# Second attention of an adaLN mixture-of-experts kernel: gate, output bias and residual moved into the projection's PSUM sum, copied out by ScalarE

## The chip, the cores and the metric

The kernel runs on one core of a Trainium2 chip. A core has TensorE (PE, matrix products into the accumulation memory PSUM), VectorE (DVE), ScalarE (ACT) and GpSimd (POOL), each with a queue of its own that is worked through in order, and SyncE (SP), which here only starts transfers. The engines meet through semaphores. The metric is the device time of one execution in microseconds (us). The kernel before takes 430.59 us, the median of three runs (430.04 to 430.75).

## The reference, cut to what matters

The program is two transformer layers over x of 8 batches x 256 tokens x 128 channels, all float32. Each layer is an attention and then a mixture of 8 experts, and each half of a layer is gated by a row vector of its batch. The change lies in the attention of the second layer:

```
# per batch: sa, ca, ga, sb, cb, gb are rows of 128, made from the condition vector
h = _layernorm(x) * (1 + ca) + sa
qkv = h @ W_qkv.T + b_qkv                       # 16 heads of 8 channels
# the tokens of a batch fall into 4 blocks of 64; each head attends inside its block
attn = softmax(scaling * q k^T);  o = attn @ v
x = x + ga * (o @ W_out.T + b_out)              # <- the line that the change rewrites
h = _layernorm(x) * (1 + cb) + sb
probs = softmax(h @ Wr + br)                    # top 2 of 8 experts with a capacity
```

What comes after needs `probs` of all tokens at once: a search over all 2048 tokens for the threshold of each expert, then the expert networks.

## The kernel before, in words

The program is five blocks, one queue each, written out by hand. Within the second attention each block runs one loop over turns `st`, and turn `st` works on several batches at once. VectorE in turn `st` takes the row maxima and subtracts them for batch st-2 (`lmax_`, `lsub_`), normalises the attention output of batch st-3 (`lnorm_`, once for each of its two tiles of 128 tokens), makes the second layer norm of batch st-4 (`z2_`) and the first layer norm of batch st (`layer_stats`, `z_`), and copies the expert logits of batch st-5 out of PSUM (`lg_`). A unit `u` is one tile of 128 tokens, two of them to a batch.

The way of one unit through the end of the attention is this. TensorE transposes the normalised head outputs `o_blk` (`lo`, matmul line L957 with input o_blk); ScalarE copies the transpose to `oT` (`lo_`, L905); TensorE multiplies by `w_outT` (`proj`, L1254) into bank 7; VectorE multiplies the product by the gate `ga` into `att` (L1775) and adds it to x (L1778), both in `x_local`; then it takes the statistics of the two tiles (`layer_stats`, L1338 to L1343), GpSimd raises the variance to the power -1/2 (`pow_`, L496), and VectorE writes z2 (L1351), from which TensorE and ScalarE make h2T (L787) and TensorE the logits (`logits`, L1055). The gated bias `bo_ga` = ga * bo_row lies ready in the rows of the first layer's gate; GpSimd adds it to x once for each batch (`x_bias`, L642). GpSimd also adds the last experts' output of the first layer to x for batches 2 to 7 (`x_experts`, L633 to L635), masks k (`km_`, L622) and writes h (`h2_`, L613 and L614).

In a turn TensorE does, in this order: scores of batch st-2 (L1217, input arena,qk), `lo` of the even unit of batch st-3, two transposes of z, the product with v of the odd unit (L1237), `proj` of the even unit, k and q (L1195), the transposes `lback` of the odd unit (L957 with o_raw), v (L1205), the eight transposes of the even probabilities (L957 with prob), `lo` of the odd unit, the eight of the odd ones, L1237 for the next batch's even unit, logits of batch st-5, `proj` of the odd unit, and `lback`. ScalarE does lo_, hT (L751), o_raw (L898), qk (L866), two exponentials (L884), h2T, the copy of the transposed probabilities (L891), lo_, the second such copy, o_raw, and v_grp (L879). Turns 10 to 13 (B+2 to B+5) only finish what is begun. `values_top2` turns exponentials of the logits into routing values, half of the tokens in turn 10 and the other half behind the loop; `search(1)` begins behind that.

## Time and profile before

| | |
|---|---|
| median of three runs | 430.59 us (430.04 to 430.75) |
| the profiled execution | 429.41 us, of which the span from its first to its last instruction is 427.7 us |
| busy share of the span | PE 72%, DVE 70%, POOL 49%, ACT 41% |
| mean granted TensorE clock | 0.876 of full speed |
| second attention, first batch's scores to the last batch's | 207.5 to 284.9 us of the span |
| its end, to the last logits | 284.9 to 309.7 us |

Busy time is the time in which an engine executes. A value in brackets at a row's end is the time for which the engine was idle before that row, and what ended the idle time. A count such as x2 after an instruction merges neighbouring ones. For a float32 product the trace has two records, for a float32 transpose one.

### The profile page before, as it was taken

The page shows a single profiled execution, that of the slowest core. Times are in us where ns is not written, and L with a number is a line of the kernel's source. Part 1 is how long each engine was busy: PE and PEld are TensorE (multiplying, and loading weights), DVE is VectorE, ACT ScalarE, POOL GpSimd, SP SyncE. Part 2 cuts the span into 40 slices and gives each one's busy share as a digit, 9 for nine tenths or more (in the row PEclk, how much of TensorE's full clock was granted, in tenths as well). Part 3 has the DMA queues.
Part 4 walks back from the last instruction along what each step waited for, and adds up shares of the span by engine and source line. Part 5 has one row for each costly group of instructions (what it writes and reads, how often), then busy time and mean ns, then how long its engine had stood idle before and what let it go on. Part 6 is the DMA issues. An engine that isn't in the chain of part 4 may idle for free.

```text
span 427.7 us, 7766 instructions
## 1 busy us (share of the span) xinstructions
PE 306.6 (72%) x2485; PEld 219.9 (51%) x2485; DVE 299.6 (70%) x1294; ACT 176.5 (41%) x382; POOL 207.6 (49%) x325
## 2 busy tenths in 40 slices
PE   3878771149999999429787887786401299999866
PEld 2667651025576776314565566564300156787754
DVE  2589768787966535487678988878488799793224
ACT  2567622330334555631476666655113302433402
POOL 3346446002767777553746664432340016677760
PEclk9999965558999999958999999999655589999989
DMA  5276679770112555677910010650100001111137
GB/s 157 73 274 248 221 263 323 231 186 11 49 49 55 168 158 172 187 216 228 389 49 2 26 28 28 195 152 27 50 1 1 0 8 38 32 42 44 41 114 219
DMA packets 42142, 50.83 MB, mean 119 GB/s; under 512 B 3907, under 2 KB 26006, under 8 KB 42102
## 3 DMA queue, kind: packets, MB, share of 16 engines
q1 hardware_dynamic: 38518, 43.61, 32.6%
q0 software_dynamic: 3584, 6.73, 5.3%
q8 instruction: 20, 0.33, 0.3%
q14 instruction: 20, 0.16, 0.1%
HBM read 29.89 MB, written 20.43 MB: 118 GB/s over the span
## 4 chain that ended last, share of the span: by engine, by line
DVE 33%; PE 21%; POOL 20%; issue 16%; DMA 7%; ACT 2%; SPq 1%; POOLq 0%; DVEq 0%
POOL arena L656 8%; POOL y_rows L672 5%; PE psum L957 5%; DVE junk L1537 4%; DVE row_max L1745 4%; POOL y_rank L672 4%; DVE prob L1754 3%; PE psum L1128 3%; PE psum L1171 3%; PE psum L1111 2%; DVE z L1351 2%; DVE arena L1619 2%; PE psum L1055 2%; POOL rstd L496 2%; DMA mod_b<-mod_rows 2%
## 5 line engine op out<-in xcount | busy, mean ns | idle before, releaser
L656 POOL DMA_INDIRECT arena<-h_rows,row_idx x56 | 54.9, 981 | 79.4 <-DVE row_idx L1638 64.2
L818 ACT ACTIVATE arena<-psum,vec_cols 128x512 f32<-128x512 f32 (+1 forms) x64 | 38.1, 602 | 54.1 <-PE psum L1111 53.4
L1128 PE MATMUL psum<-w,arena 128*128 128x128 f32 (+1 forms) x448 | 54.8, 278 | 2.8 <-ACT arena L818 2.8
L1171 PE MATMUL psum<-w_att,ident 128*128 128x384 f32 x110 | 46.5, 575 | 12.9 <-POOL gate_r L695 12.5
L1128 PEld LDWEIGHTS psum<-w,arena 128*128 128x128 f32 (+1 forms) x448 | 50.7, 182 | 6.7 <-issue 5.5
L496 POOL TENSOR_TENSOR rstd<-var_eps,minus_half 128x2 f32<-128x2 f32 x32 | 22.7, 710 | 57.6 <-DVE var_eps L1343 57.4
L1111 PE MATMUL psum<-xgT,w 128*128 128x512 f32 (+1 forms) x128 | 47.6, 514 | 1.3 <-ACT xgT L810 0.8
L1619 DVE TENSOR_SCALAR arena<-iota_t,lo 128x128 bf16<-128x128 bf16 x256 | 43.8, 272 | 0.1
L1171 PEld LDWEIGHTS psum<-w_att,ident 128*128 128x128 f32 x110 | 24.0, 228 | 28.5 <-POOL gate_r L695 12.7
L672 POOL DMA_INDIRECT y_rows<-o_e,row_idx x32 | 31.2, 975 | 13.0 <-issue 9.1
L1066 PE MATMUL psum<-count,same 128*128 128x3 bf16 x30 | 5.6, 187 | 39.6 <-DVE junk L1537 39.6
L1111 PEld LDWEIGHTS psum<-xgT,w 128*128 128x128 f32 x128 | 23.0, 190 | 17.7 <-issue 14.4
L672 POOL DMA_INDIRECT y_rank<-o_e,row_idx x24 | 23.4, 976 | 7.4 <-issue 6.7
L844 ACT ACTIVATE junk<-prob,cand 128x128 bf16<-128x128 f32 x30 | 12.0, 401 | 36.0 <-DVE cand L1570 25.2
L1460 DVE TENSOR_TENSOR y<-y,psum 128x512 f32<-128x512 f32 x20 | 12.8, 683 | 19.3 <-ACT psum L799 19.0
L1066 PEld LDWEIGHTS psum<-count,same 128*128 128x128 bf16 x30 | 3.1, 104 | 42.5 <-DVE junk L1537 42.5
L810 ACT COPY xgT<-psum 128x512 f32<-128x512 f32 (+1 forms) x16 | 8.0, 499 | 37.4 <-PE psum L957 37.4
L957 PE MATMUL psum<-ident,prob 128*128 128x128 f32 x152 | 21.0, 276 | 3.3 <-ACT prob L771 1.7
L957 PE MATMUL psum<-ident,z 128*128 128x128 f32 x64 | 14.3, 308 | 11.6 <-ACT z L735 8.4
L622 POOL TENSOR_SCALAR arena<-qk,sub_mask 128x256 f32<-128x256 f32 x32 | 14.7, 478 | 13.8 <-ACT qk L866 13.8
L1351 DVE TENSOR_SCALAR z<-x,mean_var,rstd 128x128 f32<-128x128 f32 x48 | 15.7, 370 | 7.3 <-POOL rstd L496 6.4
L1745 DVE TENSOR_REDUCE row_max<-psum 128x32 f32<-128x2048 f32 x8 | 18.3, 2282 | 2.6 <-PE psum L1217 2.6
(265 smaller groups left out, 706.3 us busy)
## 6 DMA issues: line engine op xcount, KB each, us to landing
y_rows<-zeros SPq DMA_DIRECT2D x8, 1024.0 KB, 4.7
mod_b<-mod_rows SPq DMA_DIRECT2D x2, 1536.0 KB, 11.0
h_rows<-h SPq DMA_DIRECT2D x24, 128.0 KB, 1.9
w<-in_L_ffn_W SPq DMA_DIRECT2D x1, 2048.0 KB, 11.1
w<-in_L_ffn_W SPq DMA_DIRECT2D x2, 1024.0 KB, 6.5
y_rank<-zeros SPq DMA_DIRECT2D x2, 1024.0 KB, 11.5
h_rows<-zeros SPq DMA_DIRECT2D x2, 1024.0 KB, 13.3
x<-in_L_attn_x SPq DMA_DIRECT2D x4, 256.0 KB, 4.5
```

The costliest lines, as they stand in the source:

```text
L496: g.tensor_tensor(rstd[:, n, TB * b:TB * b + TB], var_eps[:, n, TB * b:TB * b + TB], minus_half[:], ALU.pow).then_inc(s_rstd_ready[n], 1)
L656: g.indirect_dma_start(out=xg[0:m, e % LOOK, j, :], out_offset=None, in_=h_dram[l], in_offset=bass.IndirectOffsetOnAxis(ap=row_idx[0:m, e, ...
L672: g.indirect_dma_start(out=y_dram[e] if l == 0 else y_rank, out_offset=bass.IndirectOffsetOnAxis(ap=row_idx[0:m, e, j:j + 1], axis=0), in_ ...
L818: g.activation(hid[:, (e + 1) % 2, c, 0:w], hid_bank[(FC * u + c) % 3][:, 0:w], fn, bias=vec_cols[:, k:k + 1]).then_inc(s_hid_ready, 1)
L957: ins = g.transpose(dst[0:m, c:c + k], src, ident[0:k, 0:k])
L1111: g.matmul(hid_bank[(FC * u + c) % 3][:, 0:CAP[l]], w1[l][:, e, c * P:(c + 1) * P], xgT[:, e % 2, 0:CAP[l]], start=True, stop=True).then_i ...
L1128: ins = g.matmul(o, hid[:, e % 2, c, j * P:j * P + m], w2[l][:, e, c, :], start=(c == 0), stop=(c == FC - 1))
L1171: g.matmul(spare_bank[:, 0:3 * D], ident[:], w_att[:].rearrange("p k d -> p (k d)"), start=True, stop=True)
L1351: ins = g.tensor_scalar(dst[:, b % 2, t, :], x[:, i, :], mean_var[:, n, i, 0:1], rstd[:, n, i:i + 1], ALU.subtract, ALU.mult)
L1537: ins = g.tensor_scalar(junk[:, k, :], at[:], cand[:, k:k + 1], None, ALU.is_ge, ALU.add, accum_out=count[:, k:k + 1])
L1619: ins = g.tensor_scalar(onehot[:, e % 2, i, :], iota_t[:], lo[:, e, i:i + 1], None, ALU.is_equal)
L1745: link(g.tensor_reduce(top, score_banks.rearrange("p i (t j m) -> p i t j m", t=TB, m=BL), AX_X, ALU.max))
```

## The change

TensorE now forms x + ga * (o W + b) in PSUM. `proj` issues three products into the same place of bank 7: oT with `w_ga`, which is w_outT with its columns multiplied by ga; a row of ones with the row `bo_ga`; and the identity with x. ScalarE copies the sum to x (new `x_local` in its queue), and VectorE's `x_local` is gone. GpSimd makes `w_ga` for a batch one turn ahead of its use (`w_gated`, 128x128), and `x_bias` is gone. The statistics of the new x are taken one turn later for batches 0 to 5, at the head of VectorE's turn (`local_stats`), and in the turn itself for batches 6 and 7. The last turns are written out anew: the loops of all four engines stop after turn 10, the transposes, logits and z2 of batches 5 to 7 stand at earlier places, and `values_top2` is split in two, `top2_probs` (sum, reciprocal, product, eight MAX) and the rest.

```diff
-            def x_bias(b):
-                pool.wait_ge(s_z_ready, B + b + 1)
+            def w_gated(b):
+                pool.wait_ge(s_wT_ready, 1)
                 pool.wait_ge(s_bg_ready, 1)
-                g.tensor_tensor(batch_tiles(x, b), batch_tiles(x, b),
-                                bo_ga[:, b:b + 1, :].to_broadcast([P, TB, D]), ALU.add).then_inc(s_xb_ready, 1)
+                if b >= 2:
+                    pool.wait_ge(s_pr_done, TB * (b - 1))
+                g.tensor_tensor(w_ga[:, b % 2, :], w_outT[:], mod_b[1][:, b, GA, :], ALU.mult).then_inc(s_wg_ready, 1)
...
+                if 0 <= st - 4 < B - 2:
+                    pow_(3 * B + st - 4)
                 if 0 <= st - 1 < B:
                     km_(st - 1)
...
-                if 0 <= st - 3 < B:
+                if B - 2 <= st - 3 < B:
                     pow_(3 * B + st - 3)
-                if 0 <= st < B:
-                    x_bias(st)
+                if 0 <= st - 2 < B:
+                    w_gated(st - 2)
...
+            def x_local(u):
+                act.wait_ge(s_pr_done, u + 1)
+                g.copy(x[:, u, :], bank[7][:, 0:P]).then_inc(s_xl_ready, 1)
...
                     lqk_(st - 1)
+                if 0 <= st - 3 < B:
+                    x_local(TB * (st - 3))
                 if 0 <= st - 2 < B:
                     lexp_(TB * (st - 2))
                     lexp_(TB * (st - 2) + 1)
...
                     lraw_(TB * (st - 2))
+                if 0 <= st - 3 < B:
+                    x_local(TB * (st - 3) + 1)
...
             def lo(u):
                 pe.wait_ge(s_ln_ready, u + 1)
                 if u >= 1:
-                    pe.wait_ge(s_ap_ready, u)
+                    pe.wait_ge(s_xl_ready, u)
...
             def proj(u):
+                b = u // TB
+                pe.wait_ge(s_wg_ready, b + 1)
                 pe.wait_ge(s_lo_ready, u + 1)
-                g.matmul(bank[7][:, 0:P], oT[:, u % 2, :], w_outT[:], start=True, stop=True
-                         ).then_inc(s_pr_done, 1)
+                g.matmul(bank[7][:, 0:P], oT[:, u % 2, :], w_ga[:, b % 2, :], start=True, stop=False)
+                g.matmul(bank[7][:, 0:P], ones[0:1, :], bo_ga[0:1, b, :], start=False, stop=False)
+                g.matmul(bank[7][:, 0:P], ident[:], x[:, u, :], start=False, stop=True).then_inc(s_pr_done, 1)
...
-            def x_local(u):
-                b, t = u // TB, u % TB
-                dve.wait_ge(s_pr_done, u + 1)
-                dve.wait_ge(s_xb_ready, b + 1)
-                g.tensor_tensor(att[:, b % 2, t, :], bank[7][:, 0:P], mod_b[1][:, b, GA, :], ALU.mult
-                                ).then_inc(s_ap_ready, 1)
-                dve.wait_ge(s_ap_ready, u + 1)
-                link(g.tensor_tensor(x[:, u, :], x[:, u, :], att[:, b % 2, t, :], ALU.add))
+            def local_stats(b):
+                dve.wait_ge(s_xl_ready, TB * (b + 1))
+                layer_stats(3 * B + b)
...
-            for st in range(B + 6):
+            for st in range(B + 3):
+                if 0 <= st - 4 < B - 2:
+                    local_stats(st - 4)
                 if 0 <= st - 3 < B:
                     lnorm_(TB * (st - 3))
...
                 if st == B + 1:
                     top2_exponents(0, NT // 2)
+                    lg_(1, B - 4)
+                if st == B + 2:
+                    top2_probs(0, NT // 2)
...
-                if 0 <= st - 3 < B:
-                    x_local(TB * (st - 3) + 1)
-                    layer_stats(3 * B + st - 3)
+                if B - 2 <= st - 3 < B:
+                    local_stats(st - 3)
...
+            lg_(1, B - 2)
+            z2_(1, B - 1)
+            values_top2(0, NT // 2)
+            lg_(1, B - 1)
             top2_exponents(NT // 2, NT)
+            top2_probs(NT // 2, NT)
             values_top2(NT // 2, NT)
```

The order of the instructions on VectorE in a turn in the middle of the attention. Before, from the normalisation of a turn's odd unit to the row maxima of the next turn:

```order
454 L1765 RECIPROCAL inv_sum<-psum 128x16
455 L1766 TENSOR_TENSOR o_blk<-psum,inv_sum 128x128
456 L1351 TENSOR_SCALAR z<-x,mean_var,rstd 128x128 x2
457 L1775 TENSOR_TENSOR att<-psum,mod_b 128x128
458 L1778 TENSOR_TENSOR x<-x,att 128x128
459 L1338 BN_STATS stats<-x 128x6 x2
460 L1341 BN_AGGR mean_var<-stats 128x2 x2
461 L1343 TENSOR_SCALAR var_eps<-mean_var 128x2
462 L1775 TENSOR_TENSOR att<-psum,mod_b 128x128
463 L1778 TENSOR_TENSOR x<-x,att 128x128
464 L1338 BN_STATS stats<-x 128x6 x2
```

and after (z at L1382 is z2 at its first place and z at its second; statistics are L1369 to L1374):

```order
438 L1797 RECIPROCAL inv_sum<-psum 128x16
439 L1798 TENSOR_TENSOR o_blk<-psum,inv_sum 128x128
440 L1382 TENSOR_SCALAR z<-x,mean_var,rstd 128x128 x2
441 L1369 BN_STATS stats<-x 128x6 x2
442 L1372 BN_AGGR mean_var<-stats 128x2 x2
443 L1374 TENSOR_SCALAR var_eps<-mean_var 128x2
444 L1382 TENSOR_SCALAR z<-x,mean_var,rstd 128x128 x2
445 L1460 TENSOR_TENSOR lg<-psum,b_gate 128x16
446 L1369 BN_STATS stats<-x 128x6 x2
447 L1372 BN_AGGR mean_var<-stats 128x2 x2
448 L1374 TENSOR_SCALAR var_eps<-mean_var 128x2
449 L1797 RECIPROCAL inv_sum<-psum 128x16
```

The four products and sums of `x_local` are gone, and the statistics of the attention's result now stand behind z and lg, right ahead of the next turn's first normalisation.

The end of a turn on TensorE, from the product with v to the next scores. Before:

```order
212 L1237 MATMUL psum<-arena,v_grp 32x64 x16
213 L1055 MATMUL psum<-w_gate,h2T 128x8 x2
214 L1254 MATMUL psum<-w_outT,oT 128x128
215 L957 MATMUL psum<-ident,o_raw 128x128 x2
216 L1217 MATMUL psum<-arena,qk 64x256 x16
217 L957 MATMUL psum<-ident,o_blk 128x128
```

and after:

```order
226 L1255 MATMUL psum<-arena,v_grp 32x64 x16
227 L1073 MATMUL psum<-w_gate,h2T 128x8 x2
228 L1274 MATMUL psum<-w_ga,oT 128x128
229 L1275 MATMUL psum<-mod_b,ones 128x128
230 L1276 MATMUL psum<-x,ident 128x128
231 L975 MATMUL psum<-ident,o_raw 128x128 x2
232 L1235 MATMUL psum<-arena,qk 64x256 x16
233 L975 MATMUL psum<-ident,o_blk 128x128
```

One product has become three, here and at the even unit's place.

GpSimd in a middle turn, from the power for z to the masks of k. Before:

```order
126 L496 TENSOR_TENSOR rstd<-var_eps,minus_half 128x2 x2
127 L642 TENSOR_TENSOR x<-x,mod_b 128x256
128 L633 TENSOR_TENSOR w<-w 128x256
129 L634 TENSOR_TENSOR w<-w,mod_b 128x256
130 L635 TENSOR_TENSOR x<-x,w 128x256
131 L622 TENSOR_SCALAR arena<-qk,sub_mask 128x4x64 x4
```

and after:

```order
125 L497 TENSOR_TENSOR rstd<-var_eps,minus_half 128x2
126 L645 TENSOR_TENSOR w_ga<-w_outT,mod_b 128x128
127 L634 TENSOR_TENSOR w<-w 128x256
128 L635 TENSOR_TENSOR w<-w,mod_b 128x256
129 L636 TENSOR_TENSOR x<-x,w 128x256
130 L497 TENSOR_TENSOR rstd<-var_eps,minus_half 128x2
131 L623 TENSOR_SCALAR arena<-qk,sub_mask 128x4x64 x4
```

The bias of x has gone, the gated weights stand in its place, and the second power has moved behind the three instructions of `x_experts`.

## Rows read from the trace of the kernel before

**Rows 1.** The page: busy time of each engine.
```profile
PE 306.6 (72%) x2485; PEld 219.9 (51%) x2485; DVE 299.6 (70%) x1294; ACT 176.5 (41%) x382; POOL 207.6 (49%) x325
```

**Rows 2.** Busy time by turn; columns: stretch, length, PE, PEld, DVE, ACT, POOL.
```profile
217.47:228.12 10.65, 8.55 (x136) 6.28 (x135) 8.86 (x23) 7.29 (x13) 3.59 (x8) 1.00 0.01 2
...
239.12:250.66 11.54, 9.27 (x142) 7.12 (x142) 10.10 (x28) 7.66 (x14) 7.65 (x13) 1.00 0.10 26
...
262.34:273.86 11.52, 9.27 (x142) 7.12 (x142) 10.10 (x27) 7.65 (x14) 5.42 (x10) 1.00 0.23 58
273.86:284.92 11.06, 9.27 (x142) 7.12 (x142) 8.68 (x20) 7.65 (x14) 4.20 (x8) 1.00 0.91 275
```

**Rows 3.** Timeline of VectorE, one turn; columns: start, length, instruction, idle before.
```profile
259.71 0.29 DVE L1775 TENSOR_TENSOR att<-psum,mod_b 128x128 f32<-128x128 f32 x1 [1.21 <-PE psum L1254]
260.36 0.49 DVE L1338 BATCH_NORM_STATS2 stats<-x 128x6 f32<-128x128 f32 x2
261.25 0.60 DVE L1351 TENSOR_SCALAR z<-x,mean_var,rstd 128x128 f32<-128x128 f32 x2
261.85 0.24 DVE L1765 RECIPROCAL inv_sum<-psum 128x16 f32<-128x16 f32 x1
```

**Rows 4.** Timeline of TensorE, the same turn.
```profile
250.80 0.33 PE L957 MATMUL psum<-ident,o_blk 128*128 128x128 f32 x1 [1.39 <-DVE o_blk L1766]
251.86 0.49 PE L1254 MATMUL psum<-w_outT,oT 128*128 128x128 f32 x2
252.26 1.13 PE L1195 MATMUL psum<-hT,w_qkvT 128*128 128x256 f32 x4
254.32 1.16 PE L1205 MATMUL psum<-w_qkvT,hT 128*128 128x128 f32 x8 [0.49 <-ACT qk L866]
256.88 0.30 PE L957 MATMUL psum<-ident,o_blk 128*128 128x128 f32 x1 [0.38 <-DVE att L1775]
258.16 0.65 PE L1237 MATMUL psum<-arena,v_grp 128*32 128x64 f32 x32
259.21 0.47 PE L1254 MATMUL psum<-w_outT,oT 128*128 128x128 f32 x2
259.98 1.12 PE L1217 MATMUL psum<-arena,qk 32*64 32x256 f32 x32
```

**Rows 5.** Timeline of ScalarE, the same turn.
```profile
251.16 0.27 ACT L905 COPY oT<-psum 128x128 f32<-128x128 f32 x1 [2.66 <-PE psum L957]
254.23 2.19 ACT L884 ACTIVATE prob<-prob 128x1024 f32<-128x1024 f32 x2
256.77 1.00 ACT L891 COPY arena<-psum 128x1024 f32<-128x1024 f32 x1
```

**Rows 6.** Timelines of GpSimd and VectorE around the first turns.
```profile
200.21 0.84 POOL L642 TENSOR_TENSOR x<-x,mod_b 128x256 f32<-128x256 f32 x1 [0.79 <-DVE z L1351]
202.86 0.72 POOL L635 TENSOR_TENSOR x<-x,w 128x256 f32<-128x256 f32 x1
203.03 0.57 DVE L1343 TENSOR_SCALAR var_eps<-mean_var 128x2 f32<-128x2 f32 x1
```

**Rows 7.** Timelines of TensorE and VectorE at the end of the attention.
```profile
293.19 0.47 PE L1254 MATMUL psum<-w_outT,oT 128*128 128x128 f32 x2
295.31 0.25 DVE L1765 RECIPROCAL inv_sum<-psum 128x16 f32<-128x16 f32 x1
297.24 0.23 DVE L1503 TENSOR_TENSOR tmp_a<-ex,top 128x64 f32<-128x64 f32 x1
299.65 0.27 DVE L1515 SCALAR_TENSOR_TENSOR val<-tmp_a,ex 128x64 f32<-128x64 f32 x1
301.88 0.80 PE L1254 MATMUL psum<-w_outT,oT 128*128 128x128 f32 x2
307.29 0.66 PE L957 MATMUL psum<-ident,z 128*128 128x128 f32 x2 [0.31 <-issue]
309.72 0.17 DVE L1429 TENSOR_TENSOR lg<-psum,b_gate 128x16 f32<-128x16 f32 x1 [2.54 <-PE psum L1055]
```

More of the change, by code:

```diff
@@ L1297, in _ @@
                     lback(TB * (st - 2))
+            t2(1, B - 1)
+            logits(1, B - 1)
             search(1)
@@ L1485, in top2_exponents, with top2_probs @@
                 g.tensor_tensor(c, c, r.unsqueeze(2).to_broadcast([P, i1 - i0, E]), ALU.subtract).then_inc(s_ex_in, 1)
+            def top2_probs(i0, i1):
+                r, exs = tok_r[:, i0:i1], ex[:, i0:i1, :]
+                dve.wait_ge(s_ex_ready, 2 if i0 == 0 else 3)
+                link(g.tensor_reduce(r, exs, AX_X, ALU.add))
+                link(g.reciprocal(r, r))
+                link(g.tensor_tensor(exs, exs, r.unsqueeze(2).to_broadcast([P, i1 - i0, E]), ALU.mult))
+                for i in range(i0, i1):
+                    ins = g.max(top8[:, i, :], ex[:, i, :])
+                link(ins)
             def values_top2(i0, i1):
[L1489 to L1490 removed]
                 def eq(t, c):
```

45 lines of the change are left out of this document (24 added, 21 removed).

## The prediction

> **What bounds the kernel now.** Read the page's busy times first: no engine is busy for more than 72% of the span [rows 1], so single stretches have to be looked at. The change touches only the second attention. Its turns take 10.65, 11.00, 11.54, 11.68, 11.52 and 11.06 us (the second and the fourth follow from the borders of their neighbours), with TensorE granted its full clock (2.4 GHz) in every turn shown [rows 2]. In the turns with all parts VectorE is busy for 10.1 of 11.5 us and TensorE for 9.3, so VectorE looks like the bound. The timeline says something narrower: VectorE stands still once in a turn, for 1.21 us, ahead of L1775, and waits for TensorE's second projection L1254 [rows 3]. A turn is a ring through three engines, and I follow the one that begins at 250.66. TensorE transposes o_blk at 250.80, projects the even unit at 251.86, makes k and q at 252.26 [rows 4]; ScalarE takes the exponentials from 254.23 and copies transposed probabilities from 256.77 [rows 5]; TensorE multiplies by v at 258.16 and projects the odd unit at 259.21 [rows 4]; VectorE takes the product at 259.71, the statistics at 260.36, z at 261.25, the reciprocal for the next o_blk at 261.85, [rows 3] and the next row maxima begin at 262.34 [rows 2]. What stands on this ring counts, and relief of VectorE elsewhere in the turn does not.
>
> **The change, part by part.** *The ring.* The even unit's projection gets two more products. Four products of this shape (x8 records) take 1.16 us [rows 4], 0.28 each from start to start, since the last record's end trails. k and q begin now 0.40 after the projection because they wait for ScalarE; with three products they begin 0.84 after it, 0.44 later. ScalarE then has a copy of x to make ahead of its exponentials: a copy of this size takes 0.27 [rows 5], of which some 0.05 overlaps the next, so +0.22. The exponentials and the copy of 256.77 come 0.66 later. That copy takes 1.00, so it ends at 258.43 instead of 257.77. The product with v, which stood at 258.16 because lo of the odd unit had waited for VectorE's L1775 at 256.88 [rows 4] (that wait goes), can start at 258.48: +0.32. The odd projection starts 0.32 later and is 0.56 longer. Then VectorE's part of 0.65 (259.71 to 260.36) becomes a copy on ScalarE of 0.27 with about 0.04 to reach VectorE: -0.34. And z with lg, 0.60 between 261.25 and 261.85 [rows 3], leaves the ring: it stands ahead of the new statistics, in the time in which the odd unit is still being projected. Its cover: z waits for GpSimd's power, which comes behind the two parts of h, about 258.3 to 259.0, so z ends near 259.7, over 1 us ahead of the new statistics at 260.9. Sum for a turn: 0.32 + 0.56 - 0.34 - 0.60 = -0.06. A turn whose z stood on the ring gains 0.06; the last of the six, 273.86 to 284.92, has no z, and gains nothing there: 0.06 less 0.60 is +0.54. The turn of 217.47 has no z2, logits nor h2T, and that of 228.12 no logits and no h2T; the same walk gives -0.10 and -0.05. Turns: -0.10 - 0.05 - 3 x 0.06 + 0.54 = +0.2.
>
> The bounds of the unknown: two more products cost at least 2 x 0.28 = 0.56 less what a load of one weight row saves; from above, a lone projection lasts 0.47 to 0.49 [rows 4], so two more could cost 0.96, and on two places of six turns that is up to +3. I take 0.28, the figure for products that follow each other as these do. From below, if VectorE's statistics did not close the ring, scores would: they begin 0.77 after the odd projection (259.98 [rows 4]), now 0.56 more, at 260.86, and last 1.12, so the next turn's first transpose could come at about 261.9, a turn of 11.1 instead of 11.6, on four turns -2.0.
>
> *GpSimd's new place.* x_bias leaves GpSimd (0.84 for its first [rows 6]), eight times, and w_gated with half the elements comes. The bias was ahead of x_experts in the queue; now x_experts begins right behind the power and w_gated, and so lies beside the statistics and z of VectorE, where before it lay beside the row maxima. What that does is in the first turns: var_eps, an instruction of 2 elements, took 0.57 instead of the usual 0.17 and ended together with GpSimd's x instruction of 202.86 [rows 6], while the statistics ahead of it kept their pace. I charge 0.25 in each of the three turns that still have x_experts behind their z (batches 5 to 7): +0.75; it is 0 if the GpSimd instruction ends first and up to 3 x 0.73 if each time a whole one is waited out. The Trainium skill, "GPSIMD Engine Reference", section Specifications, says that GpSimd shares SBUF interfaces with VectorE and contends with VectorE instructions in a 2-port mode or with two SBUF inputs. By that rule var_eps and z are the exposed ones and the statistics are not, and the trace agrees for var_eps; taken for both parts of z in those turns too, the rule would make it nearer 2 us than 0.75.
>
> *The head.* Without the bias of batch 0, GpSimd could start x_experts(2) at 199.4 instead of 201.05, and everything behind it up to 0.8 earlier. But VectorE does x_experts(1) and z beside it and slows as above. Between a gain of 0.8 and a loss of 0.4 (one more such 0.57) I take -0.3.
>
> *The end.* It is walked from 284.92. In that turn there is no k, so the longer even projection and the copy of x are over before VectorE's first subtraction, and the odd projection stays at 293.19 [rows 7]. It is 0.56 longer, and two transposes of z2 now stand ahead of lback (0.31): the reciprocal of 295.31 moves to 296.1. Behind it: 0.63 to the transpose of o_blk, 0.26 for it, 1.05 for logits and product with v (258.16 to 259.21 [rows 4]), then projection 14 with 0.84, lback and the next reciprocal near 299.4, o_blk and z2 to 300.5, transposes, and projection 15 at 300.8. Before it was at 301.88, because VectorE had the whole first half of values_top2 in front of it, up to 299.65 + 0.27 [rows 7]; now only top2_probs stands there, and behind o_blk. From projection 15: 0.56 + 0.50 + 0.31 to the statistics at 302.2, 0.97 to their end, 0.8 for the power, 0.6 for z2, so transposes at 304.6. From such transposes to lg took 2.43 before (307.29 to 309.72 [rows 7], there at half clock): lg at 307.05. VectorE does the rest of values_top2 meanwhile, 2.68 (297.24 to 299.92 [rows 7]) from 304.5 to 307.1, just in time. The last logits are there at 307.1 and not 309.72: -2.6. From there to the end of the program nothing is changed but the names. Bounds: 0 if z2 of batch 7 is as late as before, -3.6 if the clock stays up there.
>
> Sum: +0.2 + 0.75 - 0.3 - 2.6 = -1.95, say -1.9. The profiled execution took 429.41 and would take 427.5; it lies 1.2 below the median of 430.59, and for the median I say 428.7.
>
> **The rivals.** *A, the ring closes at the scores* and not at the statistics. For it: VectorE loses four instructions a turn, and nothing but the copy of x holds the statistics back. Against it: they stand ahead of the next o_blk in VectorE's queue, and the copy can't come before the odd projection's end. Price: -2.0 for four turns and no contention (-0.75): 430.59 - 1.95 - 2.75 = 425.9.
>
> *B, the lock.* Slower than before. Place: VectorE's two z instructions and var_eps, GpSimd's w_gated and the three of x_experts, which now start right when the power ends, which is also when z starts. Price: a turn loses z's slack of 1.2 once more than one whole GpSimd instruction of 0.73 (the like of 0.72 at 202.86 [rows 6]) is waited out at z, and from there every further one; three turns at 2 x 0.73 make 4.4, less the 0.75 already counted and less z's slack of 0.4 a turn that is left: +2.4, and 430.59 - 1.95 + 2.4 = 431.1. It decides from about 0.65 us more a turn than I charge, where the 1.95 are eaten. Against it: in the first turns var_eps waited out 0.40 of one such instruction and no more.
>
> *C, the end gives nothing*: if z2 of the last batch, and not VectorE's queue, sets the last logits (it needs projection 15, copy, statistics, power), only the ring and GpSimd's part are left: +0.65, 431.2. Against it: VectorE's wait of 2.54 ahead of the last lg [rows 7] is for a pass of batch 7 that could begin only when batch 6's had ended, and batch 6 is moved ahead.
>
> **How the numbers follow.** Forecast 0.56, A 0.18, B 0.13, C 0.13. A measurement of this kernel can tell about 0.2%, 0.86 us, from no change. The forecast's own range is 427.3 to 430.2; of its 0.56 about 0.42 lie below 429.7, the rest within 0.2%. A is faster. B and C give 0.03 faster together, 0.07 the same, 0.16 slower. So faster 0.63, same 0.21, slower 0.16. The range for 8 in 10 is 425.8 to 431.1; it takes in nearly all of A and B's and C's values.
>
> **What would show it.** Right: turns of 11.6 in the middle; on VectorE a wait ahead of the statistics L1369, for ScalarE's copy of x (L914), and none for TensorE's projection; L1274 to L1276 0.84 from start to start of what follows; exponentials 3.9 to 4.1 after the transpose of o_blk instead of 3.43; the last turn before the end longer than 11.06; last lg to first row maximum of batch 0 shorter by about 2. Wrong: turns of 11.1 with scores directly ahead of the row maxima (A); var_eps or z stretched beyond 0.57 and 0.9 beside L634 to L636 (B); lg of batch 7 still 24.8 behind the last row maxima (C). The forecast is wrong as a whole if the stretch outside 199 to 310 changes by more than 0.5.

## The result

The changed kernel takes 436.21 us, the median of four runs (435.32 to 436.9); the kernel before took 430.31 us beside it (four runs, 429.14 to 430.75). The ratio is 1.0127, with a 95% interval of 1.010 to 1.0155: slower by 5.9 us, where 1.9 less was predicted. Two later series gave 436.3 for the changed kernel (ratio 1.0135, 1.0101 to 1.0168) and 431.22 for the kernel before, measured against itself (1.0028, 1.0003 to 1.0052), so the ratios of these series are sure to about 0.3%.

The profiled execution took 436.42 us, its span 434.7. The page of the kernel after answers to [rows 1], and the busy times by stretch to [rows 2]; the stretches are the head (from VectorE's first sum of `x_experts` to the first row maxima), the second turn, a turn in the middle, and the end (from the last row maxima to the first candidate of the search).

```profile
PE 315.9 (73%) x2549; PEld 230.7 (53%) x2549; DVE 292.3 (67%) x1262; ACT 178.4 (41%) x398; POOL 204.8 (47%) x325
```

```profile
197.54:210.48 12.94, 9.40 (x58) 5.55 (x57) 6.75 (x20) 2.35 (x5) 7.08 (x12) 0.74 0.96 320
220.44:231.48 11.04, 9.66 (x144) 7.37 (x143) 8.28 (x19) 7.47 (x15) 5.43 (x10) 1.00 0.01 1
254.86:266.70 11.84, 10.51 (x150) 8.22 (x150) 8.81 (x23) 7.81 (x16) 5.07 (x10) 1.00 0.09 24
290.39:319.62 29.23, 18.23 (x180) 13.54 (x180) 19.68 (x81) 9.47 (x21) 6.59 (x10) 0.79 0.11 29
```

VectorE is 7.3 us less busy, TensorE 9.3 us more, and the turns are longer though VectorE has less to do in them (8.81 against 10.10). The borders of the stretches, read from VectorE's timeline of each profile, give the account that the rest of the text works with:

| us | first x_experts at | head | seven turns | end | candidate to end of span |
|---|---|---|---|---|---|
| before | 196.26 | 11.26 | 77.40 | 29.95 | 112.83 |
| before, again | 196.54 | 11.25 | 77.41 | 30.25 | 112.85 |
| after | 197.54 | 12.94 | 79.91 | 29.23 | 115.08 |
| after, again | 196.83 | 12.35 | 79.95 | 29.87 | 115.41 |

So the time went to four places: the head +1.1 to +1.7, the turns +2.5, the end of the attention only -0.4 to -0.7, and, where the change alters no instruction, +2.3 to +2.6 behind the first candidate. Each pair of profiles (the first of each kernel, the second of each) adds up to 5.7 or 5.8, the size of the difference in the medians. The start of the first column is 0.3 to 1.3 later, of which up to 0.7 is what two profiles of one kernel differ by.

**A turn.** Timelines of the kernel after, one turn in the middle (columns as in [rows 3]); they answer to [rows 3 to 5].

```profile
255.00 0.33 PE L975 MATMUL psum<-ident,o_blk 128*128 128x128 f32 x1 [0.59 <-DVE o_blk L1798]
...
256.06 0.49 PE L1274 MATMUL psum<-w_ga,oT 128*128 128x128 f32 x2
256.48 0.48 PE L1275 MATMUL psum<-mod_b,ones 1*128 1x128 f32 x2
256.89 0.49 PE L1276 MATMUL psum<-x,ident 128*128 128x128 f32 x2
257.21 1.03 PE L1213 MATMUL psum<-hT,w_qkvT 128*128 128x256 f32 x4
...
259.01 0.27 ACT L914 COPY x<-psum 128x128 f32<-128x128 f32 x1
259.15 2.03 ACT L888 ACTIVATE prob<-prob 128x1024 f32<-128x1024 f32 x2
...
261.51 1.03 ACT L895 COPY arena<-psum 128x1024 f32<-128x1024 f32 x1
...
262.64 0.65 PE L1255 MATMUL psum<-arena,v_grp 128*32 128x64 f32 x32 [0.21 <-issue]
263.35 0.66 DVE L1382 TENSOR_SCALAR z<-x,mean_var,rstd 128x128 f32<-128x128 f32 x2 [1.55 <-POOL rstd L497]
...
263.69 0.47 PE L1274 MATMUL psum<-w_ga,oT 128*128 128x128 f32 x2
...
264.82 0.38 PE L975 MATMUL psum<-ident,o_raw 128*128 128x128 f32 x2
265.02 0.27 ACT L914 COPY x<-psum 128x128 f32<-128x128 f32 x1 [1.14 <-PE psum L1276]
265.32 0.49 DVE L1369 BATCH_NORM_STATS2 stats<-x 128x6 f32<-128x128 f32 x2 [1.23 <-ACT x L914]
...
266.20 0.26 DVE L1797 RECIPROCAL inv_sum<-psum 128x16 f32<-128x16 f32 x1
...
266.70 2.28 DVE L1777 TENSOR_REDUCE row_max<-psum 128x32 f32<-128x2048 f32 x1
```

The ring is the one predicted: VectorE's idle time ends with ScalarE's copy of x (1.23), z waits for its power off the ring, and k and q stand behind three products. Measured from the row maxima that begin the turn (254.86 here, 250.66 before), with the differences that the prediction worked out beside them:

| place on the ring | before | after | difference | predicted |
|---|---|---|---|---|
| even projection | 1.20 | 1.20 | 0 | 0 |
| k and q | 1.60 | 2.35 | +0.75 | +0.44 |
| exponentials | 3.57 | 4.29 | +0.72 | +0.66 |
| product with v | 7.50 | 7.78 | +0.28 | +0.32 |
| odd projection | 8.55 | 8.83 | +0.28 | +0.32 |
| second statistics | 9.70 | 10.46 | +0.76 | +0.54 |
| reciprocal | 11.19 | 11.34 | +0.15 | -0.06 |
| next row maxima | 11.68 | 11.84 | +0.16 | -0.06 |

The turn of the kernel before that is shown here, 11.68, is its longest; its neighbours take 11.54 and 11.52 with the odd projection 0.15 earlier, so against them the changed turn is 0.3 longer.

One step stands out: the three products take 1.15 from start to start of what follows (256.06 to 257.21), where 0.84 was predicted, and 1.13 at the odd unit (263.69 to 264.82). A second one hides behind it: from k and q to the product with v it is 5.43 instead of 5.90, 0.47 less, where the prediction had 0.12 less. ScalarE's copy of x was to put the exponentials 0.22 further behind the copy of q and k (`qk`); they start 0.87 behind it instead of 0.80 (259.15 less 258.28, and 254.23 less 253.43), and the copy of transposed probabilities comes 2.36 behind them instead of 2.54.

**The head and the end.** Timelines of the kernel after. The rows up to 204.10 are of batch 0, in the stretch of [rows 6], where z took 0.60 before; the rest is the pass of the last unit, which answers to [rows 7].

```profile
200.69 0.71 POOL L634 TENSOR_TENSOR w<-w 128x256 f32<-128x256 f32 x1
200.81 1.47 DVE L1382 TENSOR_SCALAR z<-x,mean_var,rstd 128x128 f32<-128x128 f32 x2 [0.92 <-POOL rstd L497]
202.34 0.69 PE L975 MATMUL psum<-ident,z 128*128 128x128 f32 x2 [3.54 <-DVE z L1382]
...
204.10 1.93 PE L1213 MATMUL psum<-hT,w_qkvT 128*128 128x256 f32 x4
...
306.56 0.45 PE L1274 MATMUL psum<-w_ga,oT 128*128 128x128 f32 x2
306.94 0.63 PE L1275 MATMUL psum<-mod_b,ones 1*128 1x128 f32 x2
307.50 0.80 PE L1276 MATMUL psum<-x,ident 128*128 128x128 f32 x2
...
308.70 0.49 DVE L1369 BATCH_NORM_STATS2 stats<-x 128x6 f32<-128x128 f32 x2 [0.90 <-ACT x L914]
...
310.59 0.60 DVE L1382 TENSOR_SCALAR z<-x,mean_var,rstd 128x128 f32<-128x128 f32 x2 [0.84 <-POOL rstd L497]
311.24 0.69 PE L975 MATMUL psum<-ident,z 128*128 128x128 f32 x2 [2.30 <-DVE z L1382]
...
312.16 0.71 DVE L1540 TENSOR_SCALAR tok_r<-tok_r 128x8 f32<-128x8 f32 x1
...
314.47 0.17 DVE L1460 TENSOR_TENSOR lg<-psum,b_gate 128x16 f32<-128x16 f32 x1
```

In the head GpSimd's first sum of x_experts lies under z, z takes 1.47, TensorE stands still for 3.54, and the granted clock of the stretch is 0.74 (1.00 before: 196.26 to 207.52): k and q take 1.93 instead of 1.13. The clock falls to the lower of its two levels (1.2 GHz) in the middle of the head, as these windows show, first of the kernel after, then of its second profile:

```profile
201.33:208.16 6.83, 5.82 (x15) 3.86 (x16) 4.05 (x12) 1.61 (x3) 3.57 (x7) 0.50 0.99 344
```

```profile
201.26:204.68 3.42, 3.05 (x7) 2.00 (x8) 2.81 (x9) 0.78 (x1) 1.51 (x3) 0.50 1.02 362
```

Of TensorE's wait only 0.87 is z's. It was 0.61 and 1.31 in the two profiles of the kernel before and 3.54 and 2.93 after; the rest comes from how late VectorE's first sum starts against TensorE's earlier work, and that differs between profiles of one kernel. In the end everything comes in the predicted order, and later than predicted.

### The profile page after: what moved, and what is told of

It reads as the page before. It is cut to its first block, busy times and chain, and to the rows that moved or that the text cites. A ratio compares the mean times of both kernels' runs of the same rounds, so it can differ in the third digit from the quotient of the medians.

```text
span 434.7 us, 7873 instructions
## 1 busy us (share of the span) xinstructions
PE 315.9 (73%) x2549; PEld 230.7 (53%) x2549; DVE 292.3 (67%) x1262; ACT 178.4 (41%) x398; POOL 204.8 (47%) x325
## 4 chain that ended last, share of the span: by engine, by line
PE 32%; DVE 24%; POOL 19%; issue 14%; DMA 7%; ACT 3%; SPq 0%; DVEq 0%; POOLq 0%; ACTq 0%
POOL arena L658 8%; PE psum L975 6%; POOL y_rows L674 5%; DVE junk L1569 4%; PE psum L1189 3%; POOL y_rank L674 3%; PE psum L1146 3%; PE psum L1334 2%; PE psum L1129 2%; PE psum L1255 2%; PE psum L1223 2%; DVE arena L1651 2%; DMA mod_b<-mod_rows 2%; POOL rstd L497 2%; PE psum L1213 2%
## 5 line engine op out<-in xcount | busy, mean ns | idle before, releaser
L1189 PE MATMUL psum<-w_att,ident 128*128 128x384 f32 x110 | 44.8, 557 | 13.1 <-POOL gate_r L697 12.7
L1189 PEld LDWEIGHTS psum<-w_att,ident 128*128 128x128 f32 x110 | 23.1, 220 | 27.3 <-POOL gate_r L697 12.9
L1382 DVE TENSOR_SCALAR z<-x,mean_var,rstd 128x128 f32<-128x128 f32 x48 | 18.2, 420 | 14.4 <-POOL rstd L497 14.3
```

The costliest lines, as they stand in the source:

```text
L1189: g.matmul(spare_bank[:, 0:3 * D], ident[:], w_att[:].rearrange("p k d -> p (k d)"), start=True, stop=True)
L1382: ins = g.tensor_scalar(dst[:, b % 2, t, :], x[:, i, :], mean_var[:, n, i, 0:1], rstd[:, n, i:i + 1], ALU.subtract, ALU.mult)
```

## The experiments

**The changed kernel once more, and the kernel before once more.** They give the scatter of the account above.

> The changed kernel once more, unaltered, for a second profile. In the first pair of profiles the changed kernel was 7.0 us longer: 1.3 ahead of the attention (up to VectorE's first sum of x_experts), 1.7 from there to the first row maxima, 2.5 in the seven turns, -0.7 from the last row maxima to the routing values, 2.2 behind them. Theory 1: what lies outside the attention (1.3 and 2.2) is transfers that differ from execution to execution; here those two stretches come out differently by a microsecond or so, and the other three repeat within 0.1. Rival: they are caused by the change and repeat too. Time 436.2, within 0.7, by both.

> The kernel before once more, for a second profile. The changed kernel's two profiles are 0.6 and 1.3 longer than the first of before up to VectorE's first sum of x_experts, and 2.3 and 2.6 longer behind the routing values, though nothing is changed there. Theory 1: the first profile of before fell low in those two stretches (it took 429.41, the median is 430.6); a second one has 196.5 to 197.5 and 113.5 to 115. Rival: it repeats 196.3 and 112.8, and the change costs 2 to 3 us outside the attention. Time 430.6 by both.

Measured: 436.3 and 431.22 us, and the table above. The turns repeat to 0.04. The stretch behind the first candidate repeats to 0.02 and 0.33, so for it the first theory of both expectations falls and the rival holds: the 2.3 us behind the candidate come with the change. The start of the head moves by 0.7 in the changed kernel, the head itself varies by 0.6, the end by 0.3 to 0.6.

**The wait of GpSimd's products for z.** What was taken away is the overlap of `x_experts` and `w_gated` with z.

```diff
             def x_experts(b):
+                pool.wait_ge(s_z_ready, B + b - 1)
...
             def w_gated(b):
+                pool.wait_ge(s_z_ready, min(B + b + 3, 2 * B))
```

> GpSimd's x_experts and w_gated wait until VectorE has written z, as the bias of x did before. Theory 1: in the changed kernel GpSimd's instructions start the moment the power ends, hold what VectorE's z needs (z of batch 0 takes 1.47 us instead of 0.60), TensorE gets z 0.9 later, idles 3.5 and falls to half its clock for the first k, q and v. With the wait z takes 0.60, and VectorE's first x_experts sum to the first row maxima takes 11.3 us instead of 12.9, with the clock at 1.00: 434.5. The turns stay at 11.84. Rival: the first stretch is longer for another reason (transfers at the same time), stays at 12.9, and the time at 436.2.

Measured: 434.6 us (ratio 1.0083, 1.0057 to 1.011). z of batch 0, in VectorE's timeline of this kernel:

```profile
200.66 0.60 DVE L1384 TENSOR_SCALAR z<-x,mean_var,rstd 128x128 f32<-128x128 f32 x2 [0.92 <-POOL rstd L497]
```

It takes 0.60 again, and the head 11.48 instead of 12.35 to 12.94, with a clock of 0.85: TensorE stood still for 2.21 here, and the clock was at the lower level for 3.41 us. So z under GpSimd's sum costs the head 0.87. What is left above the 11.25 of before is 0.2 where the lower clock lasts 3.4 us and 0.8 where it lasts 6.8.

The turns are not shorter: 11.07, 11.54, 12.34, three of 11.84. There z has its slack. The one that is longer by 0.50 shows where GpSimd does reach the ring, in the last instruction of the new statistics. First VectorE's timeline, then GpSimd's:

```profile
252.70 0.68 DVE L1376 TENSOR_SCALAR var_eps<-mean_var 128x2 f32<-128x2 f32 x1
```

```profile
252.63 0.72 POOL L637 TENSOR_TENSOR x<-x,w 128x256 f32<-128x256 f32 x1
```

It takes 0.68 instead of 0.17, which is the 0.50. The changed kernel has the same thing once, with 0.36 in its third turn, 0.19 of the 0.53 by which that turn is longer. The head and the turns leave the kernel about 0.4 to 1.0 shorter than the changed one; the stretch behind the first candidate is 114.04, 1.0 to 1.4 less, so not all of the 1.6 in the medians is the lock's.

**The product of one row.** The bias is summed from 128 rows of 1/128 instead of one row of ones, so the product has the full array's shape; another kernel takes 32 rows of 1/32.

```diff
-                g.matmul(bank[7][:, 0:P], ones[0:1, :], bo_ga[0:1, b, :], start=False, stop=False)
+                g.matmul(bank[7][:, 0:P], mean_w[:], bo_ga[:, b, :], start=False, stop=False)
```

> The bias product has 128 rows (a matrix of 1/128, with the gated bias that lies in all 128 partitions) instead of one row; the same sum. Three products take 1.16 us from start to start of what follows, 0.42 each for the first two. Theory 1: the one-row product is what costs, since TensorE changes the shape of its tile in front of it and behind it; with 128 rows each takes 0.28 to 0.30, the three 0.88, and the turns of 11.84 become 11.3, six of them: 433.2. Rival: products that add into one place of PSUM wait for each other (0.42); the three stay at 1.16 and the time at 436.2.

> The bias product has 32 rows (a matrix of 1/32). One row took 0.42 from start to start, with another 0.10 to 0.20 on both neighbours, 128 rows 0.23. Theory 1: what costs is that TensorE changes from tiles of 128 rows to a smaller tile and back, so 32 rows cost as much as one: 1.16 for the three products, turns of 11.84. Rival: it is the single row itself, or its operand of one partition; with 32 rows the three take 0.75 and the turns are 11.07.

TensorE's timelines of the two, one even projection each: first with 128 rows, then with 32.

```profile
252.54 0.49 PE L1276 MATMUL psum<-w_ga,oT 128*128 128x128 f32 x2
252.86 0.39 PE L1277 MATMUL psum<-mod_b,mean_w 128*128 128x128 f32 x2
253.09 0.39 PE L1278 MATMUL psum<-x,ident 128*128 128x128 f32 x2
253.31 1.03 PE L1215 MATMUL psum<-hT,w_qkvT 128*128 128x256 f32 x4
```

```profile
255.83 0.49 PE L1276 MATMUL psum<-w_ga,oT 128*128 128x128 f32 x2
256.25 0.48 PE L1277 MATMUL psum<-mod_b,mean_w 32*128 32x128 f32 x2
256.66 0.49 PE L1278 MATMUL psum<-x,ident 128*128 128x128 f32 x2
256.99 1.03 PE L1215 MATMUL psum<-hT,w_qkvT 128*128 128x256 f32 x4
```

With 128 rows the starts are 0.32, 0.23 and 0.22 apart, 0.77 in all; with 32 rows 0.42, 0.41 and 0.33, 1.16, the same as with one. The smaller product costs more, and it makes its neighbours dearer too. Turns: 10.26, 10.67, 11.32, 11.07, 11.07, 11.15, that is 0.77 less in the middle, two times the 0.39 saved; median 428.45 us (0.9951, 0.9925 to 0.9977), 7.8 less than the changed kernel. Besides the turns (4.4 in all) the end is shorter, 27.62, and the stretch behind the first candidate, 114.10. With 32 rows nothing moves in the turns (11.84 to 11.85 in the middle), and the one run took 435.49 us.

The Trainium skill, "TensorE: Matmul & The Clock Gate", section "Why this matters for your kernels", says that a lone product with 32 rows takes the time of one with 128. For a product by itself no run here can say. Between products of 128 rows, which that sentence does not speak of, 32 rows cost more than 128: +0.39 for three.

**The statistics off the ring.** They stand behind the subtraction of the row maxima, and their power behind the masks of k. GpSimd's part, not shown, also puts the two parts of h behind both powers.

```diff
-                if 0 <= st - 4 < B - 2:
-                    local_stats(st - 4)
                 if 0 <= st - 3 < B:
                     lnorm_(TB * (st - 3))
...
                     lsub_(TB * (st - 2))
                     lsub_(TB * (st - 2) + 1)
+                if 0 <= st - 4 < B - 2:
+                    local_stats(st - 4)
```

> VectorE takes the statistics of the attention's result behind its two subtractions of the turn instead of ahead of the first normalisation, and GpSimd does the powers behind the masks of k and ahead of the two parts of h. Theory 1: the ring of a turn closes through the odd projection, ScalarE's copy of x, these statistics and the next o_blk; with the statistics off it the scores close it: turns of 11.84 become 11.2, five of them, and the time 433.0. Rival: TensorE and ScalarE set the turn by themselves; the turns stay at 11.8 and VectorE only waits elsewhere, 436.2. A third: z, which now comes behind more of GpSimd's work, gets onto the ring, turns of 12.2, 438.

Measured: turns of 10.70, 10.96, 11.50, 11.32, 11.31, 11.32. VectorE's timeline of this kernel, the places where the statistics now are and the next row maxima:

```profile
267.98 0.48 DVE L1371 BATCH_NORM_STATS2 stats<-x 128x6 f32<-128x128 f32 x2
...
274.69 2.29 DVE L1779 TENSOR_REDUCE row_max<-psum 128x32 f32<-128x2048 f32 x1
```

The 0.52 less in a turn shows that the statistics did close the ring; 0.64 was expected. The median is 432.86 us (1.0048, 1.0023 to 1.0073), with runs from 430.38 to 434.7; the profiled one is the lowest, and why the others lie above it stays open.

**The bias on GpSimd again, behind z.** Two products are left; `x_bias` is back, but it waits for z of the turn.

```diff
+            def x_bias(b):
+                pool.wait_ge(s_z_ready, B + b + 1)
+                pool.wait_ge(s_bg_ready, 1)
+                g.tensor_tensor(batch_tiles(x, b), batch_tiles(x, b),
+                                bo_ga[:, b:b + 1, :].to_broadcast([P, TB, D]), ALU.add).then_inc(s_xb_ready, 1)
...
+                if 0 <= st < B:
+                    x_bias(st)
                 if 0 <= st - 2 < B:
                     w_gated(st - 2)
...
-                g.matmul(bank[7][:, 0:P], ones[0:1, :], bo_ga[0:1, b, :], start=False, stop=False)
```

> The gated bias is added to x by GpSimd as in the kernel before, and the projection has two products (oT with the gated weights, identity with x); the rest is the changed kernel. Theory 1 (the one-row product is what cost): the two products take 0.53 us from start to start, as the first and the last of three did with a 128-row bias (0.30 and 0.22), against 0.75 there and 1.16 in the changed kernel; the middle turns become 11.84 - 2 x 0.63 = 10.6, unless GpSimd's extra instruction gets onto the ring through z, and the first row maxima come 11.3 to 11.5 behind VectorE's first x_experts sum, as the bias waits for z. Time 425.5. Rival: without a product between them the two still take 0.8, as products that add into one place; turns of 11.2, 429.

Measured: 423.41 us, ratio 0.9832 (0.9789 to 0.9874): 7.3 us faster than the kernel before, and 2.1 below what was expected. The turns of 10.68 are near the 10.6 expected; the end and the stretch behind it were not in that sum. The timeline of GpSimd and VectorE:

```profile
269.33 0.73 POOL L644 TENSOR_TENSOR x<-x,mod_b 128x256 f32<-128x256 f32 x1 [0.79 <-PE psum L1286]
269.62 0.48 DVE L1379 BATCH_NORM_STATS2 stats<-x 128x6 f32<-128x128 f32 x2 [0.29 <-ACT x L924]
```

The bias lies in a gap of GpSimd, beside statistics that keep their 0.48, and VectorE's wait for x is 0.29 instead of 1.23. The head is 11.25, the turns 10.02, 10.22, 11.25, 10.68, 10.67, 10.68, the end 27.20, the rest 112.82: all four places are repaired at once. The turn of 11.25 has var_eps at 0.75 beside GpSimd's first instruction of x_experts: the same effect, 0.57 more. The edit changes three things together, the third product, what waits for z, and the number of TensorE's instructions, so the shares are told apart only by the experiments above and the two at the end.

**The last h behind the parts of the routing.** On top of the kernel with 128 rows.

```diff
-                if 0 <= st - 4 < B:
+                if 0 <= st - 4 < B - 1:
                     h2_(1, st - 4)
...
             gate_parts(1)
+            h2_(1, B - 1)
```

> As the kernel whose bias product has 128 rows, and GpSimd writes h of the last batch behind its gate_parts, not while VectorE works on values_top2. Theory 1: in the changed kernel values_top2's first half took 3.5 us instead of the 2.68 before, because two of its instructions (0.50 and 0.71 instead of 0.22 and 0.17) wait for GpSimd's two parts of h; without them the stretch from the last row maxima to the first candidate becomes 26.8 instead of 27.6, and the time 427.6 if the search does not lose it again to the moved instructions. Rival: the last logits come at that time anyway, so the stretch stays at 27.6, or the search, which then runs beside h, loses 0.7; 428.4.

Measured: the end falls from 27.62 to 26.86 as expected, the median only to 427.97 us (0.9929, 0.99 to 0.9957). The search behind it takes 24.36 to its threshold instead of 23.94: h, now beside the search, takes back 0.42 of the 0.76.

**Two kernels that put these together.**

> The kernel of e4_bias_on_gpsimd (two products, the bias added by GpSimd behind z), and GpSimd makes the last batch's h behind the routing parts. Theory: the two edits add up. The turns stay at 10.68, the tail falls from 27.20 by the 0.76 that the same edit gave on top of e2_bias_128_rows, to 26.4; median 422.6. Rival: in e4 the last logits come earlier than in e2, VectorE has no work left that GpSimd's h could stretch, and the tail stays at 27.2; median 423.4.

> The kernel of c2_bias_gpsimd_last_h_late, and the statistics of the new x stand behind the subtraction of the row maxima, with their power behind the masks of k, as in e3_stats_behind_lsub. Theory: what closes the ring is VectorE's order, so taking 0.5 of statistics off it gives part of what it gave there (0.52 of a turn): turns of 10.3 to 10.4, 1.5 less over the turns with statistics, median 421.0. Rival: with two products the ring already closes through TensorE, which in e4 is idle for only 1.3 of 10.68, and the statistics have slack: turns of 10.6 to 10.7, median 422.6. Second rival: the second normalisation of the turn now waits for the later power, and turns grow by its 0.2 to 0.3: 424.

Measured: 423.83 us (0.9833, 0.9808 to 0.9858) and 422.97 us (0.9822, 0.9795 to 0.985), against 423.41 for the kernel with the bias on GpSimd alone: no difference that can be told, though 422.6 and 421.0 were expected. In the first the end is 26.46 and the search gives 0.43 back, as before. In the second the turns in the middle are 10.86, not shorter than 10.68 but longer, the second rival; VectorE's timeline shows the reason:

```profile
258.04 1.48 DVE L1395 TENSOR_SCALAR z<-x,mean_var,rstd 128x128 f32<-128x128 f32 x2 [0.88 <-POOL rstd L498]
```

The power comes late, z follows it directly, and is stretched by GpSimd's product for h, which starts right behind the power (257.89). That z lies on the ring now is argued from its place in VectorE's order, and no run takes it off.

**Where the last 2.3 us are.** In all profiles so far VectorE's rows lie at the same distance from the first candidate, to 0.1, up to 65 us and again from 71 to 95 (between these up to 0.5 later than before, and made up again; 0.4 to 0.5 later throughout where h lies beside the search). What differs is when SyncE starts to read the expert outputs back (`y<-y_rank`), which waits until GpSimd's scatters of the first seven experts have landed. SyncE's timelines, first of the kernel before, then of the kernel after, and last a line of the page of DMA queues of the kernel after, for 416.5 to 417.0 (columns: packets, MB, share of 16 engines):

```profile
412.38 3.48 SPq L462 DMA_DIRECT2D y<-y_rank  x7
```

```profile
418.97 3.43 SPq L463 DMA_DIRECT2D y<-y_rank  x7
```

```profile
q8 instruction: 1, 0.02, 12.0%
```

Counted from the first candidate this is 97.51 before and 99.35 after, though the last scatter of those that the read waits for is issued at the same distance from it (95.36 and 95.41), and so is the very last one, of the eighth expert (99.15 and 99.20). One thing was different there: a transfer of instructions of 16 KB, 12.0% of 16 engines over 0.5 us, which is 0.96 us of one engine. These transfers follow each other every 10 us or so in the attention, where TensorE has most to do; with 64 more records of products one of them falls among the last scatters. In the seven profiles of kernels with three products it starts 96.6 to 97.3 behind the first candidate, and the read of y_rank at 98.7 to 99.35, 2.0 to 2.4 behind it; in the two of the kernel before the last one is at 90.8, in the three of kernels with two products at 80.3 to 80.5, and the read at 97.5 to 98.0. Twelve profiles that agree are no proof yet, so two kernels move the transfer alone, by small products of 8 columns in TensorE's wait ahead of the search:

```diff
             logits(1, B - 1)
+            for _ in range(16):        # 24 in the other kernel
+                g.matmul(bank[1][:, 0:E], ident[:], ident[:, 0:E], start=True, stop=True)
             search(1)
```

> The kernel of e4_bias_on_gpsimd with 16 small products (128x8) in TensorE's wait between the last logits and the search; they compute nothing that is used, and bring its instruction count back to that of the changed kernel. Theory: in the changed kernel one more load of TensorE's instructions (16 KB, 0.96 us of one DMA engine) lands about 97 us after the first candidate and holds up the end of a scatter, so that the reads of y_rank start 1.8 later. Then the padded kernel shows that load at 95.5 to 97 behind the first candidate, the first read of y_rank at 98.7 to 99.4 instead of 97.6, the stretch from first candidate to end 1.2 to 2.5 longer than the 112.8 of e4, median 424.6 to 425.7; the turns and the tail are those of e4. Rival: the late read is something of the runs or of the missing GpSimd bias: 97.6, 112.8, median 423.4.

> The changed kernel with 24 such small products in the same wait, which compute nothing that is used: TensorE's loads of instructions move earlier by 96 instructions, out of the time of the last scatters. Theory: the load that was at 96.9 behind the first candidate comes at 89 to 94, the first read of y_rank at 97.5 instead of 99.35, the stretch to the end 112.8 to 113.2 instead of 115.1 to 115.4, median 434.0, with turns and tail as in the changed kernel. Rival: 99.35 and 436.2, as more code only makes more loads.

Measured: 425.83 us (0.9894, 0.9863 to 0.9925) and 437.41 us (1.0151, 1.0121 to 1.018). The added products took longer than I thought; TensorE's timeline of the second shows it, with SyncE's read below it, and then SyncE's timeline of the first:

```profile
313.45 10.39 PE L1330 MATMUL psum<-ident 128*128 128x8 f32 x48
...
420.80 3.49 SPq L463 DMA_DIRECT2D y<-y_rank  x7
```

```profile
407.82 3.44 SPq L464 DMA_DIRECT2D y<-y_rank  x7
```

They hold the transposes of the values up, so that the search's threshold comes 3.69 later in the second (27.65 behind the first candidate instead of 23.96) and 0.51 later in the first. As they stand, the second kernel's read (101.25), stretch and median miss both of its forecasts; the delay has to be taken off before they say anything. Less these, the read is at 97.56 in the second instead of 99.35, and the rest 112.76 instead of 115.1 to 115.4; in the first it is at 98.82 instead of 97.61, and the rest 115.10 instead of 112.82. The transfer lies at 94.5 (90.8 less the 3.69) and at 97.2 (96.7 less the 0.51). So both directions hold for the read: with the transfer among the last scatters it starts 1.2 to 1.8 later, with it moved away it does not, in kernels that are otherwise the same but for the small products. The medians agree in direction: 425.83 is 2.4 above 423.41, 0.5 of it the small products' own delay, and 437.41 less 3.7 is 433.7, 2.5 below 436.2.

The end of the program follows the read less closely. The stretch behind the first candidate is 113.45 to 115.41 in the seven profiles with the late transfer, 112.82 to 112.85 in three without it, and 113.20 and 114.23 in the two without it where h lies beside the search, which accounts for 0.4 of each. So 1.2 to 1.8 of the 2.3 are the transfer's; the rest, up to 1 us, comes and goes between profiles while the outputs are read back, and its cause stays open. Which part of the scatter waits for the transfer, the data or the signal, no row shows either.

## Why the prediction was wrong, step by step

- **The ring**: right in its order, and partly lucky in its length. VectorE's wait is for ScalarE's copy of x, z is off the ring, and 0.61 of it is gone there (reciprocal against statistics: +0.15 less +0.76); the statistics closed it, as the experiment that moves them shows, and not the scores (A). But the step from k and q to the product with v was mis-sized: the 0.22 for ScalarE's copy of x measured 0.07, the step as a whole fell by 0.47 instead of 0.12, and this hid a third of a microsecond of what the products cost. With the products at 128 rows, priced nearly right, the middle turns took 11.07 and not the 11.6 of the forecast.
- **"The figure for products that follow each other as these do", 0.28 for each of two more products**: this step failed. The value was read from four products of one shape, and one of the two added has another. Three products took 1.13 to 1.15, between the 0.84 of the forecast and the 1.44 of the upper bound (three lone ones of 0.48); the figure used holds for equal shapes (0.77 for three, even less). The bound was named, and the price of leaving the shape was inside it, but the value was taken at the wrong end. That a row of ones is cheaper to load, which the lower bound allowed for, no run shows: one row costs as much as 32 and more than 128. The middle turns are 0.2 to 0.4 longer than forecast. By the experiment with 128 rows the shape is worth 0.77 a turn; that kernel takes 428.45, near the 428.7 of the forecast, but by luck: its turns add up to 75.5 where the forecast had 78.4, its head is 1.1 longer where 0.3 less was forecast, and the stretch behind the candidate 1.3 longer where nothing was.
- **The turns**: +2.5 instead of +0.2 with +0.75 for GpSimd. The last one became 0.78 longer (+0.54 predicted), the second and the third 0.39 and 0.53 longer (0.10 and 0.05 shorter predicted).
- **GpSimd's lock in the turns**: mechanism right, place wrong. The first-norm z takes 1.09 beside `w_gated` and `x_experts` and 0.65 beside `w_gated` alone, all of it in VectorE's slack; with GpSimd waiting for z it is 0.60, and the turns are no shorter. What reaches the ring is the var_eps of the new statistics, once, with 0.19; 0.75 was charged for three turns.
- **The head**: -0.3 predicted with +0.4 as the bound, +1.1 to +1.7 measured. The bound was the price of one var_eps; what was stretched was z, by 0.87, and the clock was not in the sum at all: TensorE stood still for 2.93 to 3.54, and the granted clock of the stretch fell from 1.00 to 0.74 to 0.86, which cost 0.2 to 0.8. The page of the Trainium skill named in the prediction pointed at z as exposed, and the trace agrees (1.47 against 0.60); it was priced at z for the turns and not for the head, the one place where z has no slack.
- **The end**: -2.6 predicted, -0.4 to -0.7 measured. The last projection is where it was placed (16.17 behind the row maxima, 15.9 predicted). From there to the statistics 2.14 instead of 1.37: three products while the clock falls (0.63 and 0.80 for the second and third; the granted clock is 0.50 from 307.15 on). From the transposes of z to lg 3.23 instead of 2.43: "just in time" was not, since GpSimd's h stretches VectorE's rest of values_top2 (0.71 for an instruction that takes 0.17 in the other half), and lg waits behind it. These two terms of 0.8 each, with 0.3 for the later last projection, ate 1.9 of the 2.6. With products of full shape the end is 27.62 (-2.3), with two products 27.20 (-2.75), and with h out of the way as well 26.86 and 26.46: the gain was there, and the products ate most of it.
- **"From there to the end of the program nothing is changed but the names"**: wrong by 2.3 to 2.6 us, one of the largest terms. The instructions are the same, but their number ahead of them is not, and a transfer of code moved among the last scatters; it accounts for 1.2 to 1.8, and the rest stays open. Nothing in the prediction asked for it; the condition that the forecast falls if the stretch outside 199 to 310 changes by more than 0.5 did catch it.
- **The rivals**: B had the direction, slower, and the engine, but with 431.1 it was 5 too low, and the lock worked in the head, not in three turns. C, an end that gives nothing, came out nearly true in size (-0.4 to -0.7), but for another cause than it gave. The upper end of the range, 431.1, missed because products, head and code add up, while each rival was priced alone.

## What to carry to other kernels

A product added on a ring is priced by its shape among its neighbours: products of equal shape follow each other in 0.22 to 0.32 here, one with fewer rows takes 0.41 and slows those beside it, 0.39 more for the three, so that filling it up to 128 rows, or giving it to an engine with a gap, is worth more than the instruction looks. When work leaves one engine, ask what now begins at the moment at which the other engine resumes, first of all at the one place that has no slack. And when the number of instructions changes by a hundred, look at where the transfers of code fall, since one of them uses a DMA engine for a microsecond beside whatever is being scattered there.

## What the hardware showed that was not expected

- A float32 product of 1 or of 32 rows between two of 128 rows: starts 0.42, 0.41 and 0.33 apart, against 0.32, 0.23 and 0.22 with 128 rows; 0.39 more for three, independent of how few rows.
- z (two instructions, 0.60) takes 1.47 to 1.48 when a GpSimd sum or product of 256 columns starts with it or just ahead of it, and 1.09 beside `w_gated`; var_eps (2 columns, 0.17) takes 0.36 to 0.75; statistics beside the same instructions keep 0.47 to 0.49.
- A transfer of 16 KB of instructions among the last scatters makes the reads that wait for them start 1.2 to 1.8 later; the program ends 0.6 to 2.6 later in the profiles that have it.
- Small products of 8 columns, each with a new load of the same weights, take 0.43 each (10.39 for 24) at a granted clock of 0.50, that is at the lower of the two levels; 128x128 products of one shape at the full clock follow each other in 0.22 to 0.32.
